# A decoder layer: score banks of cross attention in halves, other banks for maxima and the last stage, and a new order of calls

## The chip, the cores and the metric

The kernel runs on all 8 cores of one Trainium2 chip. Each core takes 2 of the 16 sequences and shares nothing with the others. The metric is the device time of the slowest core, in microseconds (us).

## What is computed

For x (16, 100, 256) and a context (16, 361, 256), all float32:

```python
x = layernorm(x + attn(x))                    # 8 heads of 32; scores below the 10th largest of a row are dropped;
                                              # a gate mixes attn with attn @ blockdiag(Wd), then Wo
x = layernorm(x + xattn(x, ctx_1024))         # 16 heads of 16; softmax(q k^T / 4) v over 361 keys, then Wout
x = layernorm(x + ffn(x))                     # sigmoid(xr Wr) * (relu(xk Wk)^2 Wv)
# xr, xk mix each token with the token before it
```

## The kernel before

Every engine has its own program written out by hand; semaphores join them. A call such as `scores_max(b, n)` is a helper that waits and issues. b is the sequence (0 or 1), c one of two chunks of 128 features, S = 100 the tokens, and one tensor `ps` covers the 8 PSUM banks. What runs when is set by the order of calls on each engine: an engine takes no call before those ahead of it in its list.

**Self attention.** TensorE projects q and k (`project_qk`) and scores (`scores1`). VectorE finds for each block (b, c) of four heads what is dropped: `top8`, `without_top8`, `lifted_max`, `next8`, `dropped`. TensorE makes the scores again, turned (`scores_turned`), and adds the masks (`drop_keys`); ScalarE takes the exp (`exp1`). Then come `values1`, `inverse1` and `attended1`, `turn_a1`, `distil`, `mix1`, `out1`, `residual1`, the norm (`stats`, `mean_var`, `add_eps`, a power on GpSimd, `norm`) and `turn_norm`. On VectorE the blocks (0, 0), (0, 1) and (1, 0) stand in a row, then the attended values of sequence 0, and the pieces of block (1, 1) between the pieces of sequence 0's norm. On TensorE the projections of the context (`project_k2`, `project_v2`) are strewn between all this; ScalarE copies their results out (`evac_k2`, `mask_k2`, `evac_v2`).

**Cross attention.** For each of the 16 heads of a sequence TensorE computes scores (`scores_max`, line 667) and VectorE reduces them to row maxima (`head_max`, line 978). They go through three banks, `MAX = (4, 5, 7)`, in turn. After 8 heads `max_row` (line 678) turns the maxima into a row, in the next of these banks, and ScalarE copies it with a minus sign (`evac_mrow`, line 383). `scores2(b, f)` (lines 696 and 702) then makes the scores with keys on partitions: two units of 121 keys, four pairs of heads in four tiles of 32 rows, into banks 0 to 3, and the negative maxima on top. `exp2(b, f)` (line 391) empties the four banks at once, and `scores2` of the next f waits for it. There are 3 such fills for a sequence. `values2(b, u)` (line 727) multiplies a unit with the values, four tiles of 32 columns at once, into bank 6 (`OUT2`); `evac_oT` (line 396) copies that after three units, and the next chunk of values2 waits for the copy, as it starts the bank anew (line 721). Then `turn_out`, `inverse2` and `attended2`, `turn_a2`, `out2`, `residual2` and the norm.

**FFN.** `shift`, `shifted`, `mix_k`, `mix_r`, `relu_k`, `square`, `tanh_r`, `mix_out`, `receive`, `residual3`, the norm, and a store for each sequence.

Of the kernel before, what the change touches and what calls it, by code (L numbers as in the profile page):

```python
# [14 lines left out]
P = 128  # L15
# [18 lines left out]
SLOTS = 3  # L34
# [14 lines left out]
def decoder_layer(nc, x, xT, ctxT, wpack, vecs, rows, wd, wg, wgp, eye, out):  # L49
    es = ExitStack()  # L50
    with es:
# [25 lines left out]
        SPARE = 3  # L77
# [63 lines left out]
        pe2 = sb("pe2", [KEYS, SLOTS, PC, 2, 2 * S])  # L141
# [48 lines left out]
        out_done = sem("out_done")  # L190

# [24 lines left out]
        def _(pool):  # L216
# [50 lines left out]
            scaled_ident()  # L267
            gate_sigmoid()
            distil_less_one()
# [7 lines left out]
            inv_std(0, 1)  # L277
            inv_std(0, 2)
            inv_std(1, 1)
# [3 lines left out]
        def _(act):  # L283
# [4 lines left out]
            def evac_q1(c):  # L288
                act.wait_ge(vec_in, 16)
                act.wait_ge(q1_ps, c + 1)  # L290
                act.activation(q1[:, c].rearrange("p b s -> p (b s)"), ps[:, QK1["q1"][c], 0:NB * S], ACT.Identity,
                               bias=v(f"bq1_{c}")).then_inc(q1_ok, 1)
# [68 lines left out]
            def mix_constant(b):  # L361
                act.wait_ge(gbd_ok, NB)
                for c in range(C):
                    act.wait_ge(aT1_ok[b], c + 1)
                    act.activation(aTc[b][:, c], aT1[b][:, c], ACT.Identity, bias=gbd[:, c, b:b + 1]
                                   ).then_inc(aTc_ok[b], 1)
# [13 lines left out]
            def evac_mrow(b, c):  # L380
                act.wait_ge(mrow_ps[b], c + 1)
                slot = (HC2 + 1) * (c + 1) - 1 + b * (H2 + C)
                act.activation(negm[b][:, c], ps[:, MAX[slot % len(MAX)], 0:2 * S], ACT.Copy, scale=-1.0  # L383
                               ).then_inc(mrow_ok[b], 1)

            def exp2(b, f):
                act.wait_ge(t_ps, FILLS * b + f + 1)
                n = FILLS * b + f
                if n >= SLOTS:
                    act.wait_ge(pv2_ps, 2 * (n - SLOTS + 1))  # L390
                act.activation(pe2[:, n % SLOTS].rearrange("p j u k -> p j (u k)"), ps[0:KEYS, FOUR:FOUR + PC, 0:4 * S],  # L391
                               ACT.Exp, scale=SCALE2).then_inc(exp_ok, 1)

            def evac_oT(b, c):
                act.wait_ge(pv2_ps, UNITS * b + NK * (c + 1))
                act.activation(oT[b][:, 2 * c:2 * c + 2].rearrange("p g q -> p (g q)"),  # L396
                               ps[:, OUT2, 2 * c * S:2 * (c + 1) * S], ACT.Copy).then_inc(oT_ok[b], 1)
# [37 lines left out]
            gate_values()  # L435
            evac_v1()
            exp1(0, 0)
            evac_k2(0, 0)
            evac_k2(0, 1)
            mask_k2(0, 0)  # L440
            exp1(0, 1)
            evac_v2(0, 0)
            mask_k2(0, 1)
            evac_v2(0, 1)
            evac_aT1(0)
            mix_constant(0)
            exp1(1, 0)
            evac_k2(1, 0)
            evac_k2(1, 1)
            mask_k2(1, 0)  # L450
            exp1(1, 1)
            evac_x1T(0)
            round_q2(0)
            evac_v2(1, 0)
            evac_aT1(1)
            mix_constant(1)
            mask_k2(1, 1)
            evac_v2(1, 1)
            evac_mrow(0, 0)
            evac_x1T(1)  # L460
            round_q2(1)
            exp2(0, 0)
            evac_mrow(0, 1)
            exp2(0, 1)
            evac_mrow(1, 0)
            exp2(0, 2)
            evac_oT(0, 0)
            evac_mrow(1, 1)
            exp2(1, 0)
            evac_oT(0, 1)  # L470
            exp2(1, 1)
            evac_aT2(0)
            exp2(1, 2)
            evac_oT(1, 0)
            evac_x2T(0)
            evac_oT(1, 1)
# [3 lines left out]
            evac_aT2(1)  # L480
# [6 lines left out]
        def _(pe):  # L487
# [5 lines left out]
            def project_qk(c):  # L493
                pe.wait_ge(xT_in, 16)
                pe.wait_ge((qk_in, qk2_in)[c], 16)
# [81 lines left out]
            def drop_keys(b, c):  # L577
                pe.wait_ge(nbig_ok, 1)
                for j in range(HC1):
                    pe.wait_ge(drop_ok[b], HC1 * c + j + 1)  # L580
                    last = pe.matmul(ps[0:S, TURN + j, 0:S], drop[b][:, HC1 * c + j], nbig[:], start=False, stop=True)
# [14 lines left out]
            def turn_a1(b):  # L596
                pe.wait_ge(ident_in, 16)
                pe.wait_ge(a1_ok[b], 2)
# [5 lines left out]
            def distil(b):  # L604
                pe.wait_ge(wdm_ok, 1)
                pe.wait_ge(aT1_ok[b], C)
# [5 lines left out]
            def out1(b):  # L612
                pe.wait_ge(o1_in, 16)
                pe.wait_ge(mix_ok[b], C)
# [12 lines left out]
            def project_q2(b):  # L627
                pe.wait_ge(late_in, 16)
                pe.wait_ge(x1T_ok[b], 1)
# [6 lines left out]
            def free_max_bank(b, n):  # L636

                if n >= len(MAX):
                    before_b, before_n = b, n - len(MAX)
                elif b > 0:  # L640
                    before_b, before_n = b - 1, H2 + C + n - len(MAX)
                else:
                    if n < 2:
                        pe.wait_ge(v2_ok[1], n + 1)
                    else:
                        pe.wait_ge(qh_ok[0], C)
                        pe.wait_ge(qm_ok[0], C)
                    return
# [505 lines left out]
```

## Time and profile before

| what | us |
|---|---|
| median of 3 runs (lowest, highest) | 137.34 (136.22, 138.12) |
| the profiled execution | 136.32 |
| its span, slowest core | 134.5 |
| TensorE busy | 98.2 (73%) |
| VectorE busy | 51.3 (38%) |
| ScalarE busy | 33.5 (25%) |

A span runs from the first to the last instruction of a core; the time of an execution also has what lies around it. PE is TensorE's matmul, PEld its weight load, DVE VectorE, ACT ScalarE, POOL GpSimd. The granted clock is TensorE's, as a share of 2.4 GHz. An fp32 product is recorded as two instructions, so a count of 8 is four calls of matmul. "L667" is line 667 of the kernel. A merged row gives start, time from the first start to the last end, engine, line, operation, what is written and read, and in brackets the idle time before it with what ended it.

### The profile page before, as it was taken

What the parts mean: (1) busy time and instruction counts of PE and PEld (TensorE: products, weight loads), DVE (VectorE), ACT (ScalarE), POOL (GpSimd) and SP (SyncE); (2) the same over time, 40 slices, a digit from 0 to 9 for tenths busy, and PEclk for the clock granted to TensorE, in tenths of its full rate; (3) what the DMA queues carried; (4) which work ended last, traced back from release to release, by engine and by line L of the source; (5) the groups of instructions that cost most, each with busy time, mean ns of one, the idle gap of its engine ahead of it and who ended that gap; (6) DMA issues with size and microseconds to landing.
All of it is one profiled execution on the core that took longest, in us unless ns stands there. A gap on an engine that the chain in (4) does not pass through costs nothing.

```text
span 134.5 us, 1935 instructions; the slowest of 8 cores (123.2 to 134.5 us)
## 1 busy us (share of the span) xinstructions
PE 98.2 (73%) x734; PEld 68.9 (51%) x734; DVE 51.3 (38%) x186; ACT 33.5 (25%) x72; POOL 10.0 (7%) x35
## 2 busy tenths in 40 slices
PE   6878898959897929488999873763984868903940
PEld 2656665737575706146867732642862546502710
DVE  6214999003256312781560540520020045265041
ACT  3122304560632360001241205005035012201200
POOL 3050102200003000200000000000000010020001
PEclk9999999996899655555555555555555577785568
DMA  4799940000000000000000000000000000010001
GB/s 114 192 275 308 282 175 3 0 0 0 0 0 0 5 2 0 0 0 0 0 5 0 0 0 5 0 0 0 5 0 0 0 0 5 2 30 1 0 0 30
DMA packets 3313, 4.84 MB, mean 36 GB/s; under 512 B 408, under 2 KB 2208, under 8 KB 3176
## 3 DMA queue, kind: packets, MB, share of 16 engines
q1 hardware_dynamic: 2488, 4.38, 11.4%
q10 hardware_dynamic: 816, 0.34, 1.0%
q8 instruction: 6, 0.10, 0.3%
q14 instruction: 3, 0.02, 0.1%
HBM read 4.51 MB, written 0.20 MB: 35 GB/s over the span
## 4 chain that ended last, share of the span: by engine, by line
PE 55%; issue 13%; DVE 13%; ACT 13%; DMA 3%; POOL 2%; POOLq 0%; ACTq 0%; DVEq 0%
PE ps L667 6%; PE ps L696 6%; PE ps L727 5%; PE ps L498 4%; ACT pe L391 4%; PE ps L547 4%; DVE m L978 4%; PE ps L591 3%; PE ps L563 3%; PE ps L520 3%; DMA w<-in_wpack 3%; PE ps L678 3%; PE ps L632 2%; PE ps L616 2%; POOL rstd L261 2%
## 5 line engine op out<-in xcount | busy, mean ns | idle before, releaser
L978 DVE TENSOR_REDUCE m<-ps 100x1 f32<-100x361 f32 x32 | 15.2, 526 | 16.3 <-PE ps L667 16.3
L667 PE MATMUL ps<-kh,qh 32*100 32x362 f32 x32 | 13.5, 592 | 7.7 <-DVE m L978 4.6
L667 PEld LDWEIGHTS ps<-kh,qh 32*100 32x100 f32 x32 | 5.7, 240 | 14.2 <-issue 14.1
L696 PE MATMUL ps<-qm,kt 32*121 32x200 f32 x96 | 11.8, 573 | 0.0
L391 ACT ACTIVATE pe<-ps 121x1600 f32<-121x1600 f32 x6 | 9.0, 1502 | 8.7 <-PE ps L702 8.7
L261 POOL TENSOR_TENSOR rstd<-var,mhalf 100x1 f32<-100x1 f32 x6 | 3.3, 552 | 100.5 <-DVE var L897 100.5
L727 PE MATMUL ps<-pe,vx 121*32 121x100 f32 x192 | 9.9, 374 | 0.6 <-ACT pe L391 0.6
L727 PEld LDWEIGHTS ps<-pe,vx 121*32 121x32 f32 x192 | 7.5, 168 | 2.3 <-issue 1.3
L702 PE MATMUL ps<-negm,onesr 1*121 1x200 f32 x48 | 8.6, 629 | 0.0
L547 PE MATMUL ps<-ctx,w 128*128 128x361 f32 x16 | 8.4, 644 | 0.0
L383 ACT ACTIVATE negm<-ps 128x200 fp32r<-128x200 f32 x4 | 1.3, 337 | 26.9 <-PE ps L678 26.9
L696 PEld LDWEIGHTS ps<-qm,kt 32*121 32x121 f32 x96 | 7.1, 309 | 0.9 <-issue 0.9
L498 PE MATMUL ps<-xT_sb,w 128*128 128x200 f32 x16 | 6.0, 559 | 0.6 <-DMA w<-in_wpack 0.6
L721 PE MATMUL ps<-warm 128*32 128x200 bf16 x16 | 1.5, 350 | 6.7 <-ACT oT L396 6.7
L563 PE MATMUL ps<-w,ctx 128*121 128x256 f32 (+1 forms) x24 | 5.7, 382 | 0.6 <-ACT kt L329 0.6
L623 PE MATMUL ps<-ident,xn 100*128 100x100 f32 x8 | 2.0, 339 | 5.3 <-DVE xn L901 5.3
L498 PEld LDWEIGHTS ps<-xT_sb,w 128*128 128x128 f32 x16 | 5.0, 331 | 1.6 <-DMA xT_sb<-in_xT 1.4
L563 PEld LDWEIGHTS ps<-w,ctx 128*121 128x121 f32 (+1 forms) x24 | 4.3, 183 | 1.6 <-issue 0.7
L591 PE MATMUL ps<-v,pT 100*100 100x34 f32 x32 | 4.1, 288 | 1.4 <-ACT vx L346 1.4
L702 PEld LDWEIGHTS ps<-negm,onesr 1*121 1x121 f32 x48 | 4.9, 320 | 0.0
L938 DVE TENSOR_SCALAR drop<-s,top,lift 100x100 fp32r<-100x100 f32 x16 | 4.8, 363 | 0.1
L944 DVE RECIPROCAL rden<-ps 100x8 f32<-100x8 f32 x2 | 0.4, 208 | 11.6 <-PE ps L591 11.6
(114 smaller groups left out, 148.6 us busy)
## 6 DMA issues: line engine op xcount, KB each, us to landing
w<-in_wpack SPq DMA_DIRECT2D x5, 256.0 KB, 7.6
w<-in_wpack SPq DMA_DIRECT2D x1, 1280.0 KB, 11.9
ctx<-in_ctxT SPq DMA_DIRECT2D x2, 361.0 KB, 8.1
w<-in_wpack ACTq DMA_DIRECT2D x1, 256.0 KB, 3.6
xT_sb<-in_xT SPq DMA_DIRECT2D x1, 200.0 KB, 3.2
x_sb<-in_x SPq DMA_DIRECT2D x1, 200.0 KB
row_sb<-in_rows SPq DMA_DIRECT2D x1, 200.0 KB
out<-xn SPq DMA_DIRECT2D x2, 100.0 KB
```

What stands on the lines that cost most here:

```text
L261: pool.tensor_tensor(rstd[k][b][:], var[k][b][:], mhalf[:], ALU.pow).then_inc(ln[k][b], 1)
L391: act.activation(pe2[:, n % SLOTS].rearrange("p j u k -> p j (u k)"), ps[0:KEYS, FOUR:FOUR + PC, 0:4 * S], ACT.Exp, scale=SCALE2).then_inc ...
L498: last = pe.matmul(ps[:, QK1[n][c], 0:NB * S], W[n][:, i, c * P:(c + 1) * P], xT_sb[:, i].rearrange("p b s -> p (b s)"), start=(i == 0), s ...
L547: mm = pe.matmul(ps[:, K2[u], 0:SC], W["k2"][:, i, u * P:(u + 1) * P], ctx[:, b, i], start=(i == 0), stop=(i == C - 1))
L563: mm = pe.matmul(ps[0:n, V2[b][kc // 2], (kc % 2) * D:(kc % 2 + 1) * D], ctx[:, b, i, kc * KEYS:kc * KEYS + n], W["v2"][:, i], start=(i == 0),
L591: last = pe.matmul(ps[0:S, MISC1[b], h * VW1:(h + 1) * VW1], pT1[b][:, h], v1[:, b, h], start=True, stop=True)
L667: pe.matmul(ps[0:S, MAX[(max_slot(n) + b * (H2 + C)) % len(MAX)], 0:SCR], qh[b][r, c], kh[b][r, c, t], start=True, stop=True).then_inc(max ...
L696: pe.matmul(ps[0:KEYS, FOUR + j, 2 * S * u:2 * S * (u + 1)], kt2[b][r, c, kc * KEYS:(kc + 1) * KEYS], qm[b][r, c].rearrange("p t q -> p (t ...
L702: last = pe.matmul(ps[0:KEYS, FOUR + j, 2 * S * u:2 * S * (u + 1)], onesr[r, kc // 2], negm[b][r, c], start=False, stop=True)
L727: last = pe.matmul(ps[VW2 * q:VW2 * (q + 1), OUT2, g * S:(g + 1) * S], vx[b][:, kc, h], pe2[:, n % SLOTS, j, u % 2, t * S:(t + 1) * S], st ...
L938: dve.tensor_scalar(drop[b][:, h], s1[b][:, h], top2[b][:, h, TOPK - 9:TOPK - 8], lift[b][:, h:h + 1], ALU.is_lt, ALU.add).then_inc(drop_o ...
L978: dve.tensor_reduce(m2[b][:, n:n + 1], ps[0:S, MAX[slot % len(MAX)], 0:SC], AX.X, ALU.max).then_inc(max_ok[b], 1)
```

## The change

The four score banks are filled and emptied in two halves, 0 and 1, of two banks and two row tiles each; there are six buffers for the results of exp instead of three, each half as large, and values2 works on one unit of one half at a time (24 calls of 4 matmuls instead of 12 of 8). Sequence 1 has two banks for maxima (4, 5), the rows of maxima have banks given one by one, the values of sequence 1's second chunk go to bank 5, and the last stage of sequence 0 uses banks 7 and 4. Many pairs of waits are swapped, so that the other of two semaphores is waited for first. The lists of calls are ordered anew on TensorE, VectorE, ScalarE and GpSimd. Cut to its core:

```diff
-SLOTS = 3
+HALVES = 2
+PAIRS = PC // HALVES
+SLOTS = 6
-        MAX = (4, 5, 7)
-        OUT2 = 6
+        MAX = ((4, 5, 7), (4, 5))
+        MROW = ((None, 7), (7, 4))
+        OUT2 = ((6, 6), (6, 5))
-        MISC = (4, 0)
-        RK = (5, 1)
+        MISC = (7, 0)
+        RK = (4, 1)
...
             scaled_ident()
+            distil_less_one()
             gate_sigmoid()
-            distil_less_one()
...
             inv_std(0, 1)
+            inv_std(1, 1)
             inv_std(0, 2)
-            inv_std(1, 1)
...
-            def exp2(b, f):
+            def exp2(b, f, half):
+                n = (FILLS * b + f) * HALVES + half
+                act.wait_ge(t_ps, n + 1)
                 if n >= SLOTS:
+                    act.wait_ge(pv2_ps, 2 * HALVES * ((n - SLOTS) // HALVES + 1))
+                bank = FOUR + PAIRS * half
+                act.activation(pe2[:, n % SLOTS].rearrange("p j u k -> p j (u k)"), ps[0:KEYS, bank:bank + PAIRS, 0:4 * S],
                                ACT.Exp, scale=SCALE2).then_inc(exp_ok, 1)
...
+            act.dma_start(vec[:], vecs).then_inc(vec_in, 16)
             act.dma_start(w[:, 0:2, :, 0:P], wpack[:, 0:2, :, 0:P]).then_inc(qk_in, 16)
-            act.dma_start(vec[:], vecs).then_inc(vec_in, 16)
             act.dma_start(ident[:], eye).then_inc(ident_in, 16)
-            load_tables()
             evac_q1(0)
-            evac_s1(0, 0)
             evac_q1(1)
             half_gate_bias()
+            evac_s1(0, 0)
...
+            evac_aT1(1)
+            mix_constant(1)
             evac_k2(0, 1)
             mask_k2(0, 0)
+            evac_k2(1, 0)
             mask_k2(0, 1)
+            load_tables()
             evac_k2(1, 1)
             evac_x1T(0)
             round_q2(0)
+            mask_k2(1, 0)
             evac_v2(1, 0)
+            evac_v2(1, 1)
+            evac_x1T(1)
+            evac_mrow(0, 0)
             mask_k2(1, 1)
             round_q2(1)
+            exp2(0, 0, 0)
             evac_mrow(0, 1)
+            exp2(0, 0, 1)
+            exp2(0, 1, 0)
+            exp2(0, 1, 1)
             evac_mrow(1, 0)
             evac_oT(0, 0)
+            exp2(0, 2, 0)
+            exp2(0, 2, 1)
+            exp2(1, 0, 0)
+            evac_oT(0, 1)
             evac_mrow(1, 1)
+            exp2(1, 0, 1)
...
-            def scores2(b, f):
-                if b + f > 0:
-                    pe.wait_ge(exp_ok, FILLS * b + f)
+            def scores2(b, f, half):
+                n = (FILLS * b + f) * HALVES + half
+                if n >= HALVES:
+                    pe.wait_ge(exp_ok, n - 1)
...
-                    for j in range(PC):
+                    for j in range(PAIRS * half, PAIRS * (half + 1)):
```

TensorE's new list, in words where it is long: after gate_hidden come project_v1(0), project_k2(0, 0, 0 and 1), drop_keys(0, 0), gate_out, project_v1(1), project_v2(0, 0), project_k2(0, 1, 0), project_v2(0, 1 and 2), scores_turned(0, 1), drop_keys(0, 1), and then

```diff
+            values1(0, 0)
+            scores_turned(1, 0)
+            drop_keys(1, 0)
+            values1(0, 1)
+            scores_turned(1, 1)
+            drop_keys(1, 1)
+            values1(1, 0)
+            turn_a1(0)
+            values1(1, 1)
+            distil(0)
+            project_k2(0, 1, 1)
+            turn_a1(1)
+            out1(0)
             project_k2(1, 0, 0)
             project_k2(1, 0, 1)
             project_k2(1, 1, 0)
+            distil(1)
             project_k2(1, 1, 1)
+            turn_norm(0, 0, MISC1[0], 256, x1T_ps)
+            out1(1)
+            project_q2(0)
             project_v2(1, 0)
             project_v2(1, 1)
             project_v2(1, 2)
+            for n in range(0, 5):
                 scores_max(0, n)
+            turn_norm(1, 0, MISC1[1], 256, x1T_ps)
```

In cross attention the halves of a fill stand next to each other for (0, 0), with one scores_max between, and for all fills of sequence 1; (0, 1, 0) stands alone, (0, 1, 1) and (0, 2, 0) are neighbours, (0, 2, 1) is alone. The end of the list is

```diff
             turn_out(1, 0)
             turn_out(1, 1)
+            turn_norm(0, 1, MISC[0], 0, x2T_ps)
+            turn_a2(1)
+            out2(1)
+            mix_r(0)
             mix_k(0)
-            mix_r(0)
-            turn_a2(1)
+            turn_norm(1, 1, MISC[1], 0, x2T_ps)
             mix_out(0)
-            out2(1)
-            turn_norm(1, 1, MISC[1], 0, x2T_ps)
             mix_k(1)
```

VectorE does all pieces of the four blocks (top8(0, 0), lifted_max, without_top8, top8(1, 0), ... next8(1, 1), dropped(1, 1)) before inverse1(0), then both attended1, and all 32 head_max after norm(1, 0), with mask_q2(1) between the sequences. In its last stage inverse2(1) and attended2(1) come ahead of shift(0), residual2(1) and its norm ahead of receive(0), and the last norms of both sequences are interleaved, with norm(0, 2) directly ahead of norm(1, 2).

## Rows read from the trace of the kernel before

**Rows 1.** The page of the slowest core, its first line.

```profile
span 134.5 us, 1935 instructions; the slowest of 8 cores (123.2 to 134.5 us)
```

**Rows 2.** Windows of core 3: us, then PE, PEld, DVE, ACT, POOL busy; clock, DMA share, GB/s.

```profile
20.00:30.00 10.00, 8.04 (x50) 5.50 (x48) 3.66 (x19) 5.51 (x13) 1.77 (x4) 1.00 0.00 1
...
46.00:60.00 14.00, 8.92 (x32) 4.71 (x36) 7.69 (x21) 2.35 (x7) 1.27 (x2) 0.50 0.00 1
...
60.00:70.00 10.00, 9.16 (x82) 6.56 (x78) 4.67 (x11) 2.83 (x6) 0.00 (x0) 0.50 0.00 0
```

**Rows 3.** Waits of TensorE from 46 to 110: us in total, times, longest.

```profile
PE ps L721 <- ACT oT L396: 6.7, 3, 2.4
```

**Rows 4.** Timeline of core 3, VectorE, self attention to the flow of maxima.

```profile
12.27 0.75 DVE L913 MAX8 top<-s 100x8 f32<-100x100 f32 x4
...
15.87 0.75 DVE L913 MAX8 top<-s 100x8 f32<-100x100 f32 x4
...
32.58 0.75 DVE L913 MAX8 top<-s 100x8 f32<-100x100 f32 x4
...
41.27 1.05 DVE L938 TENSOR_SCALAR drop<-s,top,lift 100x100 fp32r<-100x100 f32 x4
...
56.28 0.41 DVE L901 TENSOR_SCALAR xn<-y,mv,rstd 100x256 f32<-100x256 f32 x1 [0.23 <-POOL rstd L261]
...
56.61 2.29 DVE L978 TENSOR_REDUCE m<-ps 100x1 f32<-100x361 f32 x5
```

**Rows 5.** Timeline of core 3, TensorE: values of self attention, then first masks.

```profile
15.38 3.73 PE L520 MATMUL ps<-w,xT_sb 128*100 128x256 f32 x8
...
20.76 0.75 PE L581 MATMUL ps<-nbig,drop 100*100 100x100 f32 x4
```

**Rows 6.** Timeline of core 6, TensorE, at the full clock.

```profile
26.56 1.46 PE L547 MATMUL ps<-ctx,w 128*128 128x361 f32 x4
...
29.79 0.43 PE L575 MATMUL ps<-q,k 32*100 32x100 f32 x8 [0.16 <-ACT pT L352]
...
32.58 1.89 PE L563 MATMUL ps<-w,ctx 128*121 128x256 f32 x8
...
36.43 0.81 PE L591 MATMUL ps<-v,pT 100*100 100x34 f32 x8
```

**Rows 7.** Timeline of core 3, cross attention: maxima, fills, values, an exp.

```profile
64.57 0.62 PE L667 MATMUL ps<-kh,qh 32*100 32x362 f32 x2
...
64.59 1.02 PE L696 MATMUL ps<-qm,kt 32*121 32x200 f32 x6
...
65.32 0.53 PE L696 MATMUL ps<-qm,kt 32*121 32x200 f32 x2
...
77.04 0.89 PE L727 MATMUL ps<-pe,vx 121*32 121x100 f32 x16
...
95.19 1.04 PE L696 MATMUL ps<-qm,kt 32*121 32x200 f32 x8
...
97.31 1.50 ACT L391 ACTIVATE pe<-ps 121x1600 f32<-121x1600 f32 x1 [3.88 <-PE ps L702]
```

**Rows 8.** Timeline of core 3, last values, last copy, and sequence 1's norm.

```profile
107.58 1.56 PE L727 MATMUL ps<-pe,vx 121*32 121x100 f32 x32
...
110.77 0.33 ACT L396 ACTIVATE oT<-ps 128x200 f32<-128x200 f32 x1
...
116.47 1.03 PE L753 MATMUL ps<-w,aT 128*100 128x256 f32 x4
...
119.41 0.42 DVE L996 TENSOR_TENSOR y<-ps,xres 100x256 f32<-100x256 f32 x1
...
121.36 0.41 DVE L901 TENSOR_SCALAR xn<-y,mv,rstd 100x256 f32<-100x256 f32 x1 [0.66 <-POOL rstd L261]
```

**Rows 9.** Timeline of core 3, ScalarE: table load, copy of scores of sequence 1.

```profile
2.24 1.28 ACT L286 ACT_TABLE_LOAD   x1 [2.24 <-issue]
...
13.91 0.84 ACT L301 ACTIVATE s<-ps 100x800 f32<-100x800 f32 x1 [0.22 <-PE ps L512]
```

More of the change, by code:

```diff
@@ L190, in decoder_layer, with max_bank, mrow_bank, values_done @@
         out_done = sem("out_done")
+        def max_bank(b, n):
+            return MAX[b][(n + (1 if b == 0 and n >= HC2 else 0)) % len(MAX[b])]
+        def mrow_bank(b, c):
+            return MAX[0][HC2 % len(MAX[0])] if b + c == 0 else MROW[b][c]
+        def values_done(b, c):
+            return (FILLS * b + (NK * (c + 1) + 1) // 2) * 2 * HALVES - (2 if c == 0 else 0)
         block = es.enter_context(nc.Block())
@@ L698, in scores2 @@
                                   start=True, stop=False)
-                    pe.wait_ge(mrow_ok[b], c + 1)
-                    for j in range(PC):
+                    if u == 0 or kc == 0:
+                        pe.wait_ge(mrow_ok[b], c + 1)
+                    for j in range(PAIRS * half, PAIRS * (half + 1)):
                         r = slice(PAIR * j, PAIR * j + 1)
@@ L787, in _ @@
             project_v1(0)
-            project_v1(1)
             project_k2(0, 0, 0)
@@ L840, in _ @@
             max_row(0, 1)
-            values2(0, 0)
-            values2(0, 1)
-            scores2(0, 1)
-            for n in range(2, 7):
+            values2(0, 0, 0, 0)
+            scores_max(1, 2)
+            scores2(0, 1, 0)
+            for n in range(3, 6):
                 scores_max(1, n)
-            scores2(0, 2)
-            values2(0, 2)
-            for n in range(7, 10):
-                scores_max(1, n)
-            max_row(1, 0)
-            values2(0, 3)
-            for n in range(10, 14):
-                scores_max(1, n)
@@ L854, in _ @@
-            scores2(1, 0)
-            values2(0, 4)
-            values2(0, 5)
+            values2(0, 0, 0, 1)
+            scores_max(1, 6)
+            scores_max(1, 7)
+            scores2(0, 1, 1)
+            scores2(0, 2, 0)
+            scores_max(1, 8)
+            scores_max(1, 9)
+            values2(0, 0, 1, 0)
+            max_row(1, 0)
+            values2(0, 0, 1, 1)
+            values2(0, 1, 0, 0)
+            values2(0, 1, 1, 0)
+            scores_max(1, 10)
+            scores_max(1, 11)
@@ L857, in _ @@
+            scores2(0, 2, 1)
+            scores_max(1, 12)
+            scores_max(1, 13)
+            values2(0, 1, 0, 1)
+            values2(0, 1, 1, 1)
+            values2(0, 2, 0, 0)
             scores_max(1, 14)
             scores_max(1, 15)
+            scores2(1, 0, 0)
+            scores2(1, 0, 1)
+            values2(0, 2, 0, 1)
+            values2(0, 2, 1, 0)
+            values2(0, 2, 1, 1)
             max_row(1, 1)
-            values2(1, 0)
-            values2(1, 1)
-            scores2(1, 1)
@@ L863, in _ @@
             turn_out(0, 0)
             turn_out(0, 1)
-            values2(1, 2)
-            scores2(1, 2)
+            scores2(1, 1, 0)
+            scores2(1, 1, 1)
             turn_a2(0)
-            values2(1, 3)
-            out2(0)
-            values2(1, 4)
-            values2(1, 5)
-            turn_norm(0, 1, MISC[0], 0, x2T_ps)
+            values2(1, 0, 0, 0)
+            values2(1, 0, 0, 1)
+            values2(1, 0, 1, 0)
+            values2(1, 0, 1, 1)
+            values2(1, 1, 0, 0)
@@ L873, in _ @@
+            scores2(1, 2, 0)
+            scores2(1, 2, 1)
+            out2(0)
+            values2(1, 1, 1, 0)
+            values2(1, 1, 0, 1)
+            values2(1, 1, 1, 1)
+            values2(1, 2, 0, 0)
+            values2(1, 2, 0, 1)
+            values2(1, 2, 1, 0)
+            values2(1, 2, 1, 1)
             turn_out(1, 0)
             turn_out(1, 1)
+            turn_norm(0, 1, MISC[0], 0, x2T_ps)
+            turn_a2(1)
+            out2(1)
+            mix_r(0)
             mix_k(0)
-            mix_r(0)
@@ L1095, in _ @@
             shifted(1, xr, 0)
+            receive(0)
+            residual3(0)
+            stats(0, 2)
             receive(1)
+            mean_var(0, 2)
             residual3(1)
+            add_eps(0, 2)
             stats(1, 2)
@@ L1100, in _ @@
             add_eps(1, 2)
+            norm(0, 2)
             norm(1, 2)
```

269 lines of the change are left out of this document (115 added, 154 removed).

## The prediction

> **What bounds the kernel now.** I began with the spans of the cores: the time is that of the slowest core, 134.5 us in the profiled execution, and the others lie down to 123.2 [rows 1]. All of what follows is read on that core. Next came the busy time by stretches. From 20 to 30 us TensorE has the granted clock 1.00 and does 8.04 us of work in 10; from 46 to 60 us the clock is 0.50, its lower level of 1.2 GHz, and it does 8.92 us in 14 while VectorE is busy for 7.69 [rows 2]. So neither engine is full there: something orders them badly. The waits of TensorE between 46 and 110 us name the largest piece: three times, 6.7 us in sum, it waits for ScalarE's copy of the attended values (oT) [rows 3]. The timeline then gives the order. VectorE takes a block of four heads of self attention (top 8, the next 8, the mask) in 3.6 us, 12.27 to 15.87, but the fourth block only begins at 32.58 and its mask ends at 42.3. The first norm of sequence 1 is written at 56.28, and only then do the row maxima of cross attention flow (five in 2.29 us, 0.46 each, from 56.61) [rows 4]. The span has three parts by this: A, up to that flow, 56.6 us; B, from there to the last product of cross attention with the values, at 109.1 [rows 8], 52.5 us; C, the rest, 25.4 us.
>
> **Part A: the new order of self attention.** VectorE now does all four blocks back to back. From 12.27 that is 4 x 3.6 = 14.4 us; top8(1, 0) comes earlier than its scores are copied (the copy of sequence 1 ends near 14.75, and VectorE would be there at 13.9 [rows 9]), so I add 0.9: the last mask stands at 27.6 instead of 42.3. That takes VectorE off the path, and TensorE's queue sets the pace. In it project_v1(1) is moved behind drop_keys(0, 0): both sequences took 3.73 us, so drop_keys(0, 0) starts at 20.76 - 1.87 = 18.9 [rows 5]. Behind it, up to the first scores_max, stand these calls, priced at the full clock on a core where it was full [rows 6]: six project_k2 at 0.70 (two took 1.46 with the drain) = 4.2; six project_v2 at 0.87 = 5.2; project_v1(1) 1.0; four values1 at 0.75 = 3.0; two out1 and project_q2(0), taken like a project_v2, = 2.6; and 13 short ones (gate_out, scores_turned, drop_keys, turns, distil) at 0.43 = 5.6. Sum 21.6, so 40.5. I add 1.2 because the first 2 to 3 us may still run at the half rate of [rows 5] (3.73 us for 8 instructions of 256 columns, which take 1.89 in [rows 6]), and 0.9 for evac_x1T(0), which ScalarE now does behind evac_k2 and two mask_k2. The flow of maxima starts at 42.6 instead of 56.6. The projections of keys and values of sequence 1, which now come behind self attention, are in this sum; they cover nothing any more, and the gain is 14.0, not the 14.7 of VectorE alone.
>
> The other small moves of this part: vec is now the first load on ScalarE's queue and the first weights the second, a shift of one issue, 0.5 us, which the weights lose and the bias wins; I count 0. load_tables() is moved from the start to the middle, so a table load of 1.28 us [rows 9] may land ahead of the first evac_q1. Then it lies beside the k1 product, which stands between q1's and the first scores; uncovered it would cost 1.28, and as much again if the tables had to be loaded twice. I take 0 and keep 0 to 2.6. The swapped waits name the same semaphores and cost 0. GpSimd's distil_less_one stands ahead of gate_sigmoid; its 0.45 us wait for an input that has landed by then; 0.
>
> **Part B: halves.** Before, scores2 fills four banks, one exp of 1600 elements in a row empties them (1.50 us), and the next fill waits for it; from the first matmul of a fill to its exp it is 97.31 - 95.19 = 2.12 us [rows 7]. Now two banks at a time: exp2 on half a fill costs about 0.85, by ScalarE's 100x800 copy at 0.84 [rows 9], twelve times, 10.2 us in sum against 9.0, hidden, since ScalarE is busy for less than 3 of 10 us there [rows 2]. What the halves cost TensorE is the open point. A call of scores2 uses four tiles of 32 rows at once; half a call uses two, and each tile still has the same six passes, 1.65 us at the lower clock (the 2.12 less some 0.47 in which the last product comes out). Bounds: if a second half runs beside the first, a pair costs as much as a whole fill, 0 more; if they go in turn, 1.65 us for each pair. The trace has a near case: two maxima started at 64.57 and held two tiles; of the fill queued behind them six products are in the row that starts at 64.59, and two only come at 65.32 [rows 7]. Tiles that were free went ahead of those that come earlier in the order. So a second half will begin before the first is done, though nothing shows it running a whole half ahead. I take 0.7 us for each of the five adjacent pairs in the new order (0,1,1 with 0,2,0, and 0,0 1,0 1,1 1,2), 3.5 us, with 0 and 8.2 as ends. Two halves (0,1,0 and 0,2,1) stand alone, so there are seven slots in place of six: 1.8.
>
> The Trainium skill, "TensorEngine Tiling (Array Packing)", section Key Properties, says that different tiles run weights and matmuls independently, and that a change of the tiling mode drains the engine. The rows above agree with the first; by it alone the pairs would cost 0 and the forecast would be 3.5 us lower. The second speaks against cutting values2 into 24 calls, as each return from column tiles to row tiles would cost a drain.
>
> That drain is in the trace too: 16 products of values2 take 0.89 us and 32 take 1.56 [rows 7, 8], so 0.67 for 16 and 0.22 on top for each group. The groups between which TensorE does scores are 8 before and 7 after, so cutting costs nothing as ordered.
>
> The three waits of 6.7 us [rows 3] go: oT(0, 0) is now copied while TensorE still has maxima and scores2(0, 2, 1), oT(0, 1) is copied ahead of mrow(1, 1), and the second half of sequence 1 has a bank of its own (5). ScalarE's exp of 1.50, behind which those copies stood, is cut too. Three maxima that before lay ahead of 56.6 are now in B: 3 x 0.46 = 1.4. Sequence 1 has two banks for maxima in place of three: a product of 0.62 [rows 7], 0.46 of reduction and two handovers, some 0.2, make 1.3 us for two; that is 0.65 each where VectorE alone needs 0.46, so 16 x 0.19 = 3.0 more if nothing else fills the time. But scores2 and values2 stand between them nearly everywhere, and TensorE's own work is longer than that loop; I count 0 and keep 3.0 as the end. B: 52.5 + 1.4 - 6.7 + 1.8 + 3.5 = 52.5 us.
>
> **Part C: the tail.** Before, the last copy oT(1, 1) starts at 110.77, 1.7 after the values, behind evac_x2T(0), which waited for the norm of sequence 0; out2(1) starts at 116.47 and is done at 117.5, behind FFN products of sequence 0; and residual2(1) starts at 119.41, 1.9 later, as VectorE ran the last norm of sequence 0 first [rows 8]. Now these three are turned round. With the first taken as 1.5, the second as 1.2 and the third as 1.9, residual2(1) comes 4.6 earlier. Against it: mix_r(0) and mix_k(0) (each like a project_v2 or a little more, at the half clock some 3 us together) sit ahead of turn_norm(1, 1) while the norm takes 2.4 (119.41 to 121.77), 0.7; mix_out(0) ahead of mix_k(1), 0.5; two small VectorE operations of sequence 0 in the last norm of sequence 1, 0.4; and both stores now leave together, 0.5. C: 25.4 - 4.6 + 2.1 = 22.9.
>
> **Sum.** 42.6 + 52.5 + 22.9 = 118.0 us of span. The profiled execution took 136.32 with a span of 134.5, so 1.8 lie around it: 119.8. The median of the runs shown (137.34) is 1.0 above that execution, their spread 1.9; I forecast 120.5, between that and the median's 120.8.
>
> **Rivals.**
> 1. The halves go in turn. For it: one queue issues all of TensorE. Against it: 64.59 and 65.32 in [rows 7]. Then B gains 8.2 - 3.5 = 4.7: 125 us. Chance 0.18.
> 2. They overlap wholly, or the denser order keeps the clock at 1.00 for some 5 us more of B: 3.5 to 6 less, 115.5. For it: the skill's rule and [rows 7]. Against it: the clock was 0.50 in B even from 60 to 70 us, where TensorE was busy for 9.16 of 10 us [rows 2]. Chance 0.17.
> 3. B is paced by handovers: two banks (3.0), copies of maxima (mrow) and oT standing in ScalarE's queue ahead of halves of exp that are ready, 12 of them at about 0.4 us, 5, with some of rival 1: 130 us. For it: ScalarE's order has evac_mrow and evac_oT between most exps, each waiting for TensorE. Chance 0.12.
> 4. Slower: the granted clock falls in part A. TensorE's queue is now what sets A. If its 21.6 us of work ran at 0.50 they would take 43, and the flow would start at 64 instead of 42.6: 142 us. From a start near 60 us on (17 us lost) the kernel is slower than before. For it: A now mixes short products with waits between long ones, and in B such a mix runs at 0.50. Against it: from 20 to 30 us the clock was 1.00 with a similar mix [rows 2]. Chance 0.05.
> 5. No change that can be measured: half of rival 4 together with rival 3. Chance 0.06.
>
> The forecast (116 to 124) has 0.42. The range reaches over rivals 1 to 3: low end 111 (both halves of rival 2, and a start of the flow at 41), high end 131. What a measurement of this kernel can tell from no change is about 2%, 134.6 to 140.1. Faster by over 2%: 0.42 + 0.18 + 0.17 + 0.12 = 0.89, within 0.06, slower 0.05.
>
> **What would show it.** A: on the slowest core the last mask of keys ends at 27 to 28 us, TensorE has under 2 us of waits between 20 and 42, and the maxima flow from about 43 with clock 1.00 up to 40. B: no wait of TensorE for oT above 0.5 us; exp at 0.85 us; two adjacent halves from first product to last in 2.4 us at 0.50 (1.7 by rival 2, 3.3 by rival 1). C: residual2(1) within 6 us of the last values2. Wrong would be: a wait of TensorE in A for ScalarE (evac_k2 and masks) of several us, a clock of 0.50 there, or a B above 57 us.

## The result and the profile after

The changed kernel takes 110.56 us (109.74 to 111.53), 0.801 of the time before (95% interval 0.792 to 0.811): 26.8 us less, where 16.8 were forecast. The time lies just under the range (111 to 131). The direction was right. Of the three parts, A gained 11.0 us where 14.0 were forecast, B 8.2 where nothing was, and C 7.3 where 2.5 were. An execution counts as slow when the cores of one die run longer at a lower clock, or when it is over 1.5% above the fastest of its kernel: the ratios leave slow executions out, the medians do not, and of whole, whole1 and whole_dma only one execution each was fast (102.9, 101.6 and 98.3 us), of whole1_dma none.

The three parts of the prediction can be read off the profiled execution: A up to the flow of row maxima, B up to the end of the last values2, C the rest. First the windows of the kernel before over its parts B and C, on core 3 (us, then PE, PEld, DVE, ACT and POOL busy, the granted clock, DMA share, GB/s), and of all three parts of the changed kernel on its slowest core, 1.

```profile
56.60:109.10 52.50, 40.33 (x463) 28.65 (x462) 16.24 (x38) 12.23 (x18) 0.77 (x2) 0.50 0.00 1
109.10:134.50 25.40, 12.69 (x50) 8.67 (x46) 9.33 (x30) 3.62 (x11) 2.15 (x4) 0.70 0.03 9
```

```profile
0.00:45.60 45.60, 38.87 (x221) 29.01 (x221) 23.95 (x116) 17.10 (x41) 7.24 (x31) 0.81 0.36 100
45.60:89.90 44.30, 43.55 (x468) 34.19 (x469) 18.41 (x41) 14.34 (x27) 1.12 (x2) 0.54 0.00 1
89.90:108.00 18.10, 10.20 (x46) 6.89 (x46) 8.56 (x29) 3.55 (x11) 1.74 (x3) 0.87 0.04 13
```

| part | before | forecast | after |
|---|---|---|---|
| A | 56.6 | 42.6 | 45.6 |
| B | 52.5 | 52.5 | 44.3 |
| C | 25.4 | 22.9 | 18.1 |
| span | 134.5 | 118.0 | 108.0 |

In B TensorE idled for 12.2 us before and idles for 0.8 now; its own busy time has grown by 3.2, at a clock of 0.54 against 0.50. In C the clock went from 0.70 to 0.87. The timeline of core 1 shows the lines that answer to [rows 4], [rows 7] and [rows 8]:

```profile
7.09 2.49 PE L518 MATMUL ps<-xT_sb,w 128*128 128x200 f32 x8 [3.17 <-DMA w<-in_wpack]
...
27.89 1.05 DVE L977 TENSOR_SCALAR drop<-s,top,lift 100x100 fp32r<-100x100 f32 x4
...
45.61 3.70 DVE L1017 TENSOR_REDUCE m<-ps 100x1 f32<-100x361 f32 x8 [0.24 <-PE ps L681]
...
58.50 0.62 PE L681 MATMUL ps<-kh,qh 32*100 32x362 f32 x1
58.51 1.02 PE L709 MATMUL ps<-qm,kt 32*121 32x200 f32 x4
...
59.93 0.64 PE L716 MATMUL ps<-negm,onesr 1*121 1x200 f32 x2
...
77.22 1.02 PE L709 MATMUL ps<-qm,kt 32*121 32x200 f32 x4
77.78 0.64 PE L716 MATMUL ps<-negm,onesr 1*121 1x200 f32 x2
78.05 1.06 PE L709 MATMUL ps<-qm,kt 32*121 32x200 f32 x8
78.61 0.68 PE L716 MATMUL ps<-negm,onesr 1*121 1x200 f32 x4
79.04 0.90 PE L709 MATMUL ps<-qm,kt 32*121 32x200 f32 x4
79.47 0.64 PE L716 MATMUL ps<-negm,onesr 1*121 1x200 f32 x2
...
87.79 2.09 PE L744 MATMUL ps<-pe,vx 121*32 121x100 f32 x48
...
94.37 0.42 DVE L1035 TENSOR_TENSOR y<-ps,xres 100x256 f32<-100x256 f32 x1 [1.51 <-PE ps L769]
...
102.58 0.42 DVE L1052 SCALAR_TENSOR_TENSOR y<-th,ps 100x256 f32<-100x256 f32 x1 [1.44 <-PE ps L792]
```

The last mask of VectorE ends at 28.9, just past the 27 to 28 of the forecast. The first product waits for weights until 7.09. A lone half runs from 58.51 to 60.57, 2.06 us, and a row maximum starts beside it, on a tile that it leaves free (58.50); two adjacent halves from 77.22 to 80.11, 2.89. At 78.05 eight instructions start together: the second unit of the first half and the first unit of the second. So the second half follows one unit behind the first: three unit steps, where a whole fill has two and two halves in turn would have four. The waits for oT of [rows 3] are gone; of all waits of TensorE in B only this one is listed now:

```profile
PE ps L681 <- DVE m L1017: 0.4, 1, 0.4
```

### The profile page after: what moved, and what is told of

It is laid out like the page before. It is cut to its first block, busy times and chain, and to the rows that moved or that the text cites. A ratio compares the mean times of both kernels' runs of the same rounds, so it can differ in the third digit from the quotient of the medians.

```text
span 108.0 us, 1929 instructions; the slowest of 8 cores (101.6 to 108.0 us)
## 1 busy us (share of the span) xinstructions
PE 92.6 (86%) x734; PEld 70.1 (65%) x734; DVE 50.9 (47%) x186; ACT 35.0 (32%) x78; POOL 10.1 (9%) x35
## 4 chain that ended last, share of the span: by engine, by line
PE 71%; DVE 15%; DMA 5%; ACT 3%; issue 2%; POOLq 1%; POOL 1%; ACTq 0%; DVEq 0%
PE ps L709 10%; PE ps L681 9%; PE ps L744 8%; DMA w<-in_wpack 5%; PE ps L518 5%; PE ps L567 4%; PE ps L769 3%; PE ps L716 3%; PE ps L612 3%; DVE rest L957 3%; PE ps L691 3%; PE ps L637 3%; PE ps L653 2%; PE ps L583 2%; PE ps L786 2%; DVE drop L977 2%
## 5 line engine op out<-in xcount | busy, mean ns | idle before, releaser
L709 PE MATMUL ps<-qm,kt 32*121 32x200 f32 x96 | 17.5, 571 | 0.0
L405 ACT ACTIVATE pe<-ps 121x800 f32<-121x800 f32 x12 | 10.0, 836 | 16.1 <-PE ps L716 16.1
L716 PE MATMUL ps<-negm,onesr 1*121 1x200 f32 x48 | 13.1, 629 | 0.0
L709 PEld LDWEIGHTS ps<-qm,kt 32*121 32x121 f32 x96 | 10.8, 310 | 0.7 <-issue 0.6
L567 PE MATMUL ps<-ctx,w 128*128 128x361 f32 x16 | 7.3, 575 | 0.0
L716 PEld LDWEIGHTS ps<-negm,onesr 1*121 1x121 f32 x48 | 7.2, 319 | 0.1
L945 DVE TENSOR_SCALAR k<-ps,vec 128x200 f32<-128x200 f32 x2 | 0.9, 426 | 9.1 <-PE ps L518 9.1
L567 PEld LDWEIGHTS ps<-ctx,w 128*128 128x128 f32 x16 | 3.7, 245 | 1.5 <-issue 0.8
L612 PEld LDWEIGHTS ps<-v,pT 100*100 100x100 f32 x32 | 4.5, 228 | 0.0
L348 ACT ACTIVATE kh<-kt,vec 128x361 fp32r<-128x361 f32 x8 | 4.3, 591 | 0.0
## 6 DMA issues: line engine op xcount, KB each, us to landing
w<-in_wpack SPq DMA_DIRECT2D x1, 1280.0 KB, 12.2
```

What stands on the lines that cost most here:

```text
L348: act.activation(kh[b][:, u, t, 0:SC], kt2[b][:, u, 0:SC], ACT.Copy, scale=v(f"pair_{t}")).then_inc(kh_ok[b], 1)
L567: mm = pe.matmul(ps[:, K2[u], 0:SC], W["k2"][:, i, u * P:(u + 1) * P], ctx[:, b, i], start=(i == 0), stop=(i == C - 1))
L612: last = pe.matmul(ps[0:S, MISC1[b], h * VW1:(h + 1) * VW1], pT1[b][:, h], v1[:, b, h], start=True, stop=True)
L709: pe.matmul(ps[0:KEYS, FOUR + j, 2 * S * u:2 * S * (u + 1)], kt2[b][r, c, kc * KEYS:(kc + 1) * KEYS], qm[b][r, c].rearrange("p t q -> p (t ...
L716: last = pe.matmul(ps[0:KEYS, FOUR + j, 2 * S * u:2 * S * (u + 1)], onesr[r, kc // 2], negm[b][r, c], start=False, stop=True)
```

## The experiments

Times are medians of three rounds; beside them stands the ratio to the kernel before with its 95% interval, or, where there is none, the spread of the runs. The kernel before took 136.1, 137.8 and 136.3 us on the three chips of these runs. Parts A, B and C are cut as above, on the slowest core of each profile.

**The order of the first two loads (dma).**

```diff
-            act.dma_start(vec[:], vecs).then_inc(vec_in, 16)
             act.dma_start(w[:, 0:2, :, 0:P], wpack[:, 0:2, :, 0:P]).then_inc(qk_in, 16)
+            act.dma_start(vec[:], vecs).then_inc(vec_in, 16)
```

> The changed kernel with one thing put back: the first weights are again the first load on ScalarE's queue and the bias vector the second. On the slowest core of the changed kernel TensorE's first product starts at 7.09 us, waiting for these weights; before it was 4.48. Theory: the swap made the weights land late, and part A (to the flow of maxima, 45.6 us) is longer by that. Then the first product starts at 4.4 to 6.1 on every core, the flow at 43, and the time is 108.0 us, 2.5 less than the 110.56 of the changed kernel. Rival: the late landing is a difference between cores and executions, not of the order; then the starts stay spread from 5.8 to 7.8 and the time stays at 110.5.

109.1 us (0.806, 0.797 to 0.815). The first product starts at 4.24 to 6.08 us on the eight cores, mean 5.2; in the changed kernel at 5.79 to 7.84, mean 7.1. The flow of maxima starts at 42.6 in the mean of the cores against 44.5. One load issued 0.45 us later (1.17 instead of 0.72) landed about 1.9 us later. Executions differ too: in the changed kernel run again (last experiment) the mean is 6.1. But the means are 6.1 to 7.1 in the seven profiled executions with the changed order of loads and 4.8 to 5.2 in the seven with the old one, so the rival falls. The time fell by 1.5 us, or 1.1 against the changed kernel run again, not by 2.5. The slowest core, 1 in both profiles, starts 1.8 us earlier, at 5.26, but reaches the flow at 44.95, only 0.7 earlier. On the way its project_v1(0) takes 2.03 us against 1.11 in the changed kernel, and drop_keys(0, 0) starts at 20.33 against 18.57; why its products up to there ran slower stays open. Its clock also fell later in part A, as it does in the changed kernel (0.58 on core 1 from 30 to 40 us):

```profile
5.26 3.04 PE L518 MATMUL ps<-xT_sb,w 128*128 128x200 f32 x8 [1.34 <-DMA w<-in_wpack]
```

```profile
30.00:40.00 10.00, 10.00 (x45) 7.35 (x44) 3.34 (x11) 5.82 (x17) 1.29 (x2) 0.66 0.00 0
```

**Whole fills (whole).** A call of scores2 for half 0 makes the fill, one for half 1 nothing.

```diff
+                if half == 1:
+                    return
+                n = (FILLS * b + f) * HALVES
                 if n >= HALVES:
-                    pe.wait_ge(exp_ok, n - 1)
+                    pe.wait_ge(exp_ok, n)
...
-                    for j in range(PAIRS * half, PAIRS * (half + 1)):
+                    for j in range(PC):
...
-                last.then_inc(t_ps, 1)
+                last.then_inc(t_ps, HALVES)
```

> The changed kernel with scores2 undone alone: a fill is made whole again, four row tiles at once, where its first half stood; it waits for both exps of the fill before; exp2 still takes two banks at a time, values2 and all order stays. Theory: part B is bound by TensorE's own work in the changed kernel (43.55 busy of 44.30 us), and halves cost it work, as two adjacent ones take 2.89 us and one whole fill 2.12: five pairs by 0.8 and one slot of 2.0 less are up to 5 us less work, some of it given back to waits for exp; 107 us. Rival: the halves are what removed TensorE's idle time in part B (12.2 us before), since a fill no longer waits for all of the exp before it; then waits of 0.5 to 1.5 us at each of six fills return and the time is 113 us or more.

105.4 us (102.9 to 109.0), 5.2 less. The halves of the fills, which gave the change its name, cost time. The windows of core 4, B and C, and a fill of sequence 1:

```profile
45.70:84.70 39.00, 36.30 (x468) 26.69 (x469) 18.02 (x40) 13.86 (x27) 0.64 (x2) 0.61 0.01 2
84.70:101.10 16.40, 8.74 (x46) 5.79 (x46) 9.02 (x30) 3.67 (x11) 2.27 (x4) 0.93 0.05 14
```

```profile
76.06 1.04 PE L711 MATMUL ps<-qm,kt 32*121 32x200 f32 x8 [0.16 <-ACT pe L405]
76.61 0.65 PE L718 MATMUL ps<-negm,onesr 1*121 1x200 f32 x4
77.05 0.92 PE L711 MATMUL ps<-qm,kt 32*121 32x200 f32 x8
77.48 0.65 PE L718 MATMUL ps<-negm,onesr 1*121 1x200 f32 x4
```

A whole fill takes 2.07 us here, 0.8 less than the two halves. B is 39.0 us with TensorE busy for 36.3: 7.3 less busy, 2.0 more idle. This is not all work that the halves had added, as the clock is 0.61 against 0.54. Cut between the same calls (up to the first scores2, from there to the fill (1, 1), and behind that fill), the changed kernel on core 1 and then this one on core 4:

```profile
45.60:53.91 8.31, 7.92 (x40) 4.71 (x41) 6.00 (x13) 2.15 (x7) 0.57 (x1) 0.68 0.00 0
53.91:77.22 23.31, 22.95 (x270) 19.11 (x270) 10.13 (x22) 7.88 (x13) 0.00 (x0) 0.50 0.01 1
80.11:89.90 9.79, 9.79 (x135) 7.82 (x136) 1.60 (x5) 3.35 (x7) 0.55 (x1) 0.51 0.00 0
```

```profile
45.70:52.78 7.08, 6.55 (x41) 3.73 (x41) 6.02 (x13) 2.18 (x7) 0.61 (x1) 0.87 0.01 2
52.78:76.06 23.28, 21.11 (x271) 15.93 (x271) 10.27 (x23) 7.84 (x13) 0.00 (x0) 0.50 0.00 1
78.13:84.70 6.57, 6.57 (x135) 5.27 (x136) 1.19 (x4) 3.83 (x7) 0.02 (x1) 0.73 0.00 0
```

In the middle stretch, with four of the six fills and both kernels at 0.50, whole fills make TensorE 1.8 us less busy and the span no shorter: it waits 2.2 us instead of 0.4. Priced by their lengths, three pairs and two lone halves would have been 4.5 us more; that less of it is seen fits maxima running beside halves, but no run shows that alone. The fill (1, 1) saves 0.8 us, and the last fill, in the third stretch, some 0.8 more if it saves the same. The rest of the 5.3 us is the clock. In the first stretch, where no fill has run yet, 1.2 us go with where it happened to fall; five other cores of the changed kernel are as quick there as this one. In the last stretch some 2.4 us go with its return to 1.00, near 81.7 us here and near the end of B in the changed kernel. In the profiles of the four kernels with whole fills (whole, whole1, whole_dma, whole1_dma) all 32 cores have 1.00 in the last 2 us of B and 0.56 to 1.00 in the 7 us ahead of them. In the changed kernel, again, dma, best, tail and bank, all with half fills, 47 of 48 cores have 0.50 in those 7 us. The one exception is core 6 of again, whose part B takes 39.4 us with its halves, where the other seven take 42.9 to 44.3:

```profile
39.53:78.88 39.35, 38.63 (x468) 30.25 (x469) 18.03 (x40) 14.18 (x27) 0.61 (x2) 0.61 0.00 1
```

So the halves cost some 1.6 us directly, and more by the clock that does not come back in time. The two kernels differ in the fills alone; what in them decides when the clock returns stays open.

**Whole fills and single exps (whole1).** As above, and one exp of 1600 elements writes two of the six buffers.

```diff
+                if half == 1:
+                    return
-                act.wait_ge(t_ps, n + 1)
+                act.wait_ge(t_ps, n + HALVES)
...
+                act.activation(pe2[:, k:k + HALVES].rearrange("p s j u k -> p (s j) (u k)"),
+                               ps[0:KEYS, FOUR:FOUR + PC, 0:4 * S], ACT.Exp, scale=SCALE2).then_inc(exp_ok, HALVES)
```

> The changed kernel with halves undone in scores2 and in exp2: whole fills and one exp of 1600 elements (1.50 us), as before the change; order, banks and values2 in halves stay as changed. Theory (order and banks removed the idle time, halves cost work): within 1 us of the kernel with whole fills and half exps, 107 to 108 us. Rival (halves hide the exp): 114 us, slower than with half exps, since the first values wait 1.5 instead of 0.85 us.

104.1 us (101.6 to 104.9), 3 us below the band of the theory (107 to 108) and within the spread of the run above. So nothing of the gain in B comes from half fills or half exps: with neither it is there, and larger. The small calls of values2 and the six buffers are in this kernel too and were not tested apart.

**The tail of before (tail).** Behind the last values2 all four engines have the order of before; TensorE's part:

```diff
+            turn_norm(0, 1, MISC[0], 0, x2T_ps)
             turn_out(1, 0)
             turn_out(1, 1)
-            turn_norm(0, 1, MISC[0], 0, x2T_ps)
+            mix_k(0)
+            mix_r(0)
             turn_a2(1)
+            mix_out(0)
             out2(1)
-            mix_r(0)
-            mix_k(0)
             turn_norm(1, 1, MISC[1], 0, x2T_ps)
-            mix_out(0)
             mix_k(1)
```

> The changed kernel with the order of before behind the last values2, on TensorE, ScalarE, VectorE and GpSimd (part C alone undone). Part C took 18.1 us in the changed kernel and 25.4 before. Theory: the order did it, as residual2(1) starts 4.5 us after the last values now and 10.3 before; C goes to 23 to 25 us and the time to 116. Rival: the granted clock did it (0.87 in C now, 0.70 before), which follows from what runs before; then the time is 111 to 113 us and C's clock stays near 0.87.

115.8 us (0.837, 0.826 to 0.847): 5.2 more, by the theory.

```profile
45.30:89.60 44.30, 43.51 (x467) 34.11 (x467) 18.43 (x41) 14.39 (x27) 1.18 (x2) 0.54 0.01 1
89.60:112.10 22.50, 10.81 (x50) 7.59 (x46) 8.92 (x29) 3.56 (x11) 1.64 (x3) 0.80 0.04 10
```

B is the same to a tenth, C 22.5 instead of 18.1, and its clock 0.80 instead of 0.87. The order, with what it does to the clock, is worth 4.4 of the 7.3 us by which C got shorter; the rest was there already behind the new part B.

**Part A of before (undoA).** TensorE from gate_hidden to the third maximum, ScalarE up to the first exp2 (load_tables() first again), and VectorE up to norm(1, 0) have the lists of before, on VectorE for instance

```diff
-            top8(0, 0)
-            lifted_max(0, 0)
...
-            dropped(1, 1)
+            for b, c in ((0, 0), (0, 1), (1, 0)):
+                top8(b, c)
+                without_top8(b, c)
+                lifted_max(b, c)
+                next8(b, c)
+                dropped(b, c)
             inverse1(0)
             attended1(0)
+            top8(1, 1)
```

> The changed kernel with self attention and what is strewn into it in the order of before, on TensorE, ScalarE and VectorE, up to the fourth row maximum; parts B and C as changed, loads as changed. Theory: part A loses what it won, so the flow of maxima starts near 57 to 58 us instead of 45.6, and the time is 121 to 122 us (110.56 + 11, and less one for the three maxima that already lie in A). Rival: B or C gets back some of it because the clock falls or rises elsewhere; under 117 us.

122.8 us (0.891, 0.880 to 0.901), 12.2 more. A, up to the fourth maximum as before, is 60.1 us, 14.5 more; B is 43.5 us, so its gain doesn't hang on A; and C is 16.9 us at a clock of 0.90, which gives 1.2 back.

**Part A alone (Aonly)**, the same lists the other way round, put into the kernel before.

> The kernel before with the new order of self attention alone (TensorE, ScalarE, VectorE, up to the first row maximum); loads, table load, whole fills, single exps, banks and everything behind as before. Theory: the three parts add up: the flow starts at 43 instead of 56.6 us, with 3 more maxima in B, so 137.3 - 13.6 + 1.4 = 125 us. Rival: the order of part B of before, written for maxima that trickle in, stalls on the new start; over 129 us.

125.1 us (0.911, 0.902 to 0.921). The parts are 42.8, 53.9 and 25.2 us. The order of A is worth 12.7 here and 12.2 taken away: it adds up.

**The bank of the last values (bank).**

```diff
-        OUT2 = ((6, 6), (6, 5))
+        OUT2 = ((6, 6), (6, 6))
...
-                    if b == 0:
-                        pe.wait_ge(oT_ok[b], 1)
-                    else:
-                        pe.wait_ge(max_ok[b], H2)
+                    pe.wait_ge(oT_ok[b], 1)
```

> The changed kernel with bank 5 of sequence 1's second chunk of values undone: both chunks share bank 6 again and the second waits for the copy of the first. Theory: that copy (0.34 us, and two handovers) stood in the way before because TensorE waited for it, up to 2.4 us; it stands between values2 calls with nothing else to do, so about 0.7 us more: 111.3. Rival: it costs the whole former wait, 113 us.

113.0 us (0.819, 0.808 to 0.831); this interval and that of the changed kernel (0.792 to 0.811) overlap a little. By the time the rival is nearer, by the profile the theory: B is 45.1 us, 0.8 more, and TensorE's wait for oT is 0.5. The rest is in C, 19.4 us, at a clock of 0.68. That is no matter of one core: seven of the eight have C at 19.2 to 19.4 us and 0.68 to 0.77, the eighth 18.1 us and 0.86. What links a wait of 0.5 in B with the clock in C stays open.

```profile
PE ps L736 <- ACT oT L410: 0.5, 1, 0.5
```

```profile
91.00:110.40 19.40, 11.98 (x49) 8.17 (x46) 8.64 (x29) 3.55 (x11) 1.74 (x3) 0.68 0.04 11
```

**Loads and table load (best).** The loads as in the first run, and load_tables() ahead of evac_q1(0) again.

> The changed kernel with the first weights loaded first again and with load_tables() back at the start. Theory: as the run with the loads alone, 109.1, since the table load of 1.28 us in front of the first evac_q1 ends before the q1 product does; within 0.5 us of it. Rival: the table load delays the first evac_q1 on cores whose clock is full early; 1 us less, 108.

108.7 us (0.792, 0.779 to 0.805), against 109.1 with the loads alone, on another chip, and the intervals overlap. The place of the table load makes no difference that these runs can tell.

**Parts A and C, with part B of before (AC).** Aonly with the changed order behind the last values2.

> The kernel before with the new order of self attention (part A) and the new order behind the last values2 (part C); part B as before: its order, its banks, whole fills, single exps. Theory: the parts add up. A alone measured 125.1, and undoing C in the changed kernel cost 5.2, so 120 us; what is left to the changed kernel with whole fills and single exps (104.1) is the order and the banks of part B, 16 us. Rival: C's gain hangs on a part B that leaves no copies behind; then C gives less, 122 to 124 us.

117.2 us (116.5 to 117.4), 7.9 below Aonly. Of that up to 1.5 can be the chips, as the kernel before took 137.8 and 136.3 us on them; by the profiles C went from 25.2 to 18.2 us, 7.0, which is still more than the 4.4 of tail. The windows of core 1, and its longest wait of TensorE in B:

```profile
44.20:97.40 53.20, 40.63 (x468) 28.87 (x469) 17.54 (x40) 13.24 (x21) 0.64 (x1) 0.55 0.00 1
97.40:115.60 18.20, 10.58 (x46) 6.84 (x46) 9.08 (x31) 3.55 (x11) 2.29 (x4) 0.86 0.04 13
```

```profile
PE ps L721 <- ACT oT L396: 6.7, 3, 2.4
```

C is 18.2 us with the order alone, and its clock 0.86. B keeps its 53.2 us, its 12.6 idle ones among them, and the very wait of [rows 3] to a tenth, however early it starts. From here to a kernel with the new part B but whole fills and single exps it is 117.2 to 101.8 us (whole1_dma below, on the same chip and with the same order of loads), 15.4 less. On its two slowest cores, 5 and 7, B is 35.4 and 39.8 us, with TensorE idle for 3.3 and 2.3. So 9 to 10 of the 13 to 18 us are idle time, removed by order, banks and the small calls of values2 together; the rest is TensorE's busy time, at a clock of 0.71 and 0.57 there. Half fills and half exps on top cost 6.4 us (104.1 to 110.6, both with the changed order of loads).

**The best mixtures (whole_dma, whole1_dma) and the changed kernel again (again).**

> The changed kernel with whole fills, half exps, the first weights loaded first and load_tables() at the start. Theory: whole fills took the changed kernel from 110.6 to 105.4 and the loads from 110.6 to about 109; together 103.5 to 104. Rival: the time is then set by the clock in part A and no longer by the first product; no less than 105.

> As the kernel with whole fills and the old loads, but one exp for a fill. Theory: as between the two kernels without the loads (105.4 and 104.1), equal within their spread: 102.5 to 104. Rival: the single exp of 1.50 us delays the first values of each fill; 1 us more than with half exps.

> The changed kernel as it is, once more, for the runs beside it on this chip. Expected: 110 to 111 us, with the first product on ScalarE's first weights at 5.8 to 7.8 us. If it comes below 109, the differences of 1.5 us read for the loads are not real.

100.7 us (98.3 to 101.9) with half exps, 101.8 (99.7 to 102.1) with single ones, 110.2 (109.4 to 111.6) for the changed kernel, all on one chip. Both mixtures are below what was expected of them, by 1 to 3 us; the loads alone had given 1.1 to 1.5. B takes 35.4 to 39.8 us on the cores of the four kernels with whole fills, by where the clock comes back, and what a single step is worth can't be told finer than that. In the changed kernel run again the first product starts at 4.93 to 7.16 us, earlier than the 5.8 to 7.8 expected, and the time is as expected. The fastest kernel has the new order and banks, whole fills and the old order of loads; between half and single exps these runs don't decide.

## Why the prediction was right or wrong

**Part A: the gain was right, two steps were not.** The first reads "a shift of one issue, 0.5 us, which the weights lose and the bias wins; I count 0". The weights lost 1.9 us in the mean against the kernel with the old order of loads. From the first product to the flow it is 37.4 us in the mean of the cores in both kernels, so the flow comes later by as much.

The second is "clock 1.00 up to 40", with rival 4 at a chance of 0.05. On the eight cores of the changed kernel it is 0.58 to 0.90 from 30 to 40 us. On the slowest core this is the whole miss: drop_keys(0, 0) starts at 18.57, late weights and all, where 18.9 was forecast (project_v1(0), for one, took 1.11 us there, where half of 3.73 stood in the sum), and behind it the first product for maxima comes 26.6 us later, where 23.7 stood in the sum. Core 0 does the same 149 instructions in 22.7 us. Core 1, then core 0:

```profile
18.57:45.15 26.58, 26.06 (x149) 20.50 (x147) 16.02 (x80) 12.56 (x32) 3.56 (x7) 0.81 0.03 11
```

```profile
22.31:44.98 22.67, 22.67 (x149) 18.00 (x147) 14.80 (x67) 12.32 (x32) 3.56 (x7) 0.92 0.01 1
```

So the sum of 21.6 us at the full clock was sound, by core 0 with its 0.92, and rival 4 was real on a small scale: it cost some 3 to 4 us here, far from 21. That the flow of the kernel with the old loads starts at the forecast 42.6 in the mean is in part luck: its clock fell as well (0.66 to 0.88 from 30 to 40 us), and the 0.9 us added for evac_x1T(0), a wait that core 0 does not have, paid for some of it.

**Part B: the gain was read from one row.** The step that failed is "The three waits of 6.7 us [rows 3] go", as the only gain in the sum. TensorE's idle time in B was 52.5 - 40.33 = 12.2 us, and the change removed 11.4 of it. The 6.7 are only what was put down to oT. The same list of waits had a second large row, which the prediction gave no gain:

```profile
PE ps L667 <- DVE m L978: 4.6, 7, 1.4
```

With 11.4 in place of 6.7, and with the growth of TensorE's busy time as measured (3.2, where 5.3 and 1.4 stood in the sum), B is 52.5 - 11.4 + 3.2 = 44.3. The prices of single calls were near: 0.7 us for a pair, measured 0.8; 0.85 for an exp, measured 0.84; a lone half 1.8, measured 2.06. Their sum was too high. At the same clock four fills in halves keep TensorE busy 1.8 us longer than whole ones (whole), and B now begins at a higher clock (0.68 over its first 8.3 us, where all of B had 0.50 before), which is the second half of rival 2 in part.

Rival 1, halves in turn, is out: with the 1.65 us of the prediction a pair would take 3.7 us, where 2.89 were measured. Rival 2 in its first half, wholly side by side, is out too: it would make 2.1. Rival 3, handovers, did not show. The page "TensorEngine Tiling (Array Packing)" of the Trainium skill says, under Key Properties, that tiles run independently; the trace agrees that a later call's tiles start while an earlier call still runs, but only one unit ahead, and 0.8 us of each pair is left.

**Part C: three errors of one sign.** From the last values to residual2(1) it is 4.5 us, where 5.7 stood. The four losses of 2.1 were mostly covered: mix_k(1) started when xk was ready, with mix_out(0) done before, and the stores cost 0.15 instead of 0.5. And the clock was taken as before. The FFN of sequence 1, from residual2(1) to the last receive, takes 8.2 us where [rows 8] and the profile before give 9.9: the same three groups of products that took 2.03, 1.91 and 1.91 us now take

```profile
99.48 1.14 PE L777 MATMUL ps<-xk,w 128*128 128x100 f32 x8 [0.38 <-DVE xk L1046]
...
100.45 1.03 PE L786 MATMUL ps<-w,xr 128*100 128x256 f32 x4
...
101.44 1.11 PE L792 MATMUL ps<-w,ka 128*100 128x256 f32 x4
```

By tail and AC the order is worth 4.4 to 7.0 us of C, and the clock rose with it. What the clock alone is worth, one kernel shows: in best, C takes 16.5 us on core 6 and 17.9 to 18.2 on the others, at 0.86 to 0.87.

```profile
83.44:99.90 16.46, 8.52 (x47) 5.82 (x46) 8.97 (x30) 3.67 (x11) 1.81 (x4) 0.99 0.05 14
```

**The whole.** A was 3.0 too low, B 8.2 and C 4.8 too high: 10.0 us of span. The bounds were wide enough in A; the range failed since B's gain had no upper bound of its own: idle time gone altogether was in no rival. Most of what was written on B weighed the price of halves, and nothing asked what the new order would do with whole fills, which is 5 to 6 us faster still.

## What to carry to other kernels

When an order is rewritten, bound the gain of a stretch by its length less the busy time of the engine that must do the work there, and not by the largest wait that has a name. Compare two kernels between the same calls and at the same clock before busy time is called work: here more than half of what separates whole from half fills in B came with the clock. Row tiles are width: a call that fills all four, cut into two halves one behind the other, takes 0.8 us more, so keep the fill whole unless something else uses the free tiles. And on a queue of loads at the start no swap is free: price it by when the bytes land, not by the issue.

## What the runs showed that was not expected

- Two calls on different row tiles overlap by one unit only: 2.06 us for a half alone, 2.89 for two in a row, 2.07 for the whole fill, all at the clock of 0.50.
- In a stretch of 23.3 us at the clock of 0.50, 1.8 us less work of TensorE shortened nothing; it became waits.
- The first weights (256 KB) landed 1.9 us later in the mean for an issue 0.45 us later, with loads of SyncE's queue issued beside them; 1.0 us later when the same kernel ran again.
- With whole fills the granted clock was back at 1.00 for the last 2 us of B on all 32 profiled cores; with half fills it was so on one of 48. On the slowest core of the changed kernel TensorE was busy for 9.79 of the last 9.79 us of B at 0.51.
- The granted clock in the last part was 0.70 before and 0.86 to 0.93 with the new order of that part (AC, changed kernel, whole), 0.68 in one kernel with the same order there (bank). In the same kernel 0.99 instead of 0.87 was worth 1.5 us of 18.
